# Sums over a partition axis as matmuls with one moving column instead of 64

## The chip, the cores and the metric

The kernel runs on one core of a Trainium2 chip. The metric is the device time in microseconds of one execution, the median of several runs. One execution was also taken by the hardware profiler; its time (3527.42 us) and its span from the first to the last instruction (3525.6 us) are the ones that the rows below add up to.

## The reference

Two layers follow each other on `x` of shape (8, 1024, 128), everything in float32. The first is a gated delta-rule attention with 16 heads (DK = 64, DV = 128); the second is a small feed-forward layer that the change doesn't touch.

```
x = x + layernorm(attn(layernorm(x)))
x = x + layernorm(ffn(layernorm(x)))

attn:  q, k, v = silu(causal_conv(x @ W.T))         per head, 4 taps
       q, k    = v / max(|v|, 1e-6)                 l2 norm over the 64 channels
       S_t     = a_t (S - b_t k k^T S) + k v^T      the recurrence over time
       o       = S_t q_t
       o       = o / sqrt(mean(o * o) + 1e-6)       rms norm over the 128 channels
       out     = o.reshape(...) @ Wo.T
```

The change is in how three sums over channels are made: that of k*k (for the norm of k), that of q*q (for the norm of q) and that of o*o (for the rms norm).

## The kernel before, in words

The sequence of 1024 positions is cut into 16 chunks of 64, and the 16 heads into 8 pairs, which gives `STEPS` = 128 steps. Each step handles one chunk of one head pair for all 8 batch entries at once. The channels of a pair's two heads lie on the two halves of the 128 partitions (`HALF`: partitions 0 to 63 and 64 to 127).

Each step is spread over three bodies of a software pipeline: in one pass the body works on step n (projection, convolution, decay and Gram matrix of the new chunk), on step m = n - 1 (inversion of the triangular system, K and V transposes) and on step l = m - 1 (output, state update, `Wo`). The order of the work on every engine is written out by hand in `sp_body`, `pe_body`, `act_body`, `dve_body` and `pool_body`. Each engine executes its list in order. The engines meet only through semaphores, two for each product: `wait_ge` ahead of a consumer, and a second wait where a buffer is reused. `nc.Fori` repeats the body 125 times; a body is about 24.8 us long.

Sums over the partition axis are done on TensorE: the squares are the stationary operand (loaded by LDWEIGHTS) and a block of ones is the moving one. Before the change the block of ones has 64 columns, so each sum comes out 64 times, and VectorE reads one of the 64 copies (`tiny`, `[:, :, 0:4, 0]`).

- `pe_nk` (L523): squares of k (`sq_kt`), 16 matmuls of 64 rows x 64 weight columns x 64 moving columns. It writes banks 2 and 3; `dve_n2` (L860) reads them.
- `pe_nq` (L533): squares of q, 16 matmuls of the same size, banks 4 and 5; `dve_nqs` (L874) reads them.
- `pe_ms` (L698): squares of o (`osq`), 16 matmuls of 128 rows x 64 weight columns x 64 moving columns, banks 2 and 3; `dve_ro_in` (L882) reads them.

The profile shows each float32 matmul as two records (two LDWEIGHTS and two MATMUL), so 16 matmuls are 32 records.

The order around the three, as far as the steps of the prediction need it. TensorE: `pe_proj` 0 (L502), `pe_u` (L637), `pe_vtr` (L571), `pe_ds` (L687), `pe_o` (L650, L653), `pe_proj` 1, `pe_ktr` (L564), `pe_gram_p` (L554), `pe_ks` (L626), `pe_dec` (L513), **`pe_ms`**, **`pe_nk`**, `pe_proj` 2, `pe_gram_k` (L544), `pe_y`, `pe_wo` (L707), `pe_z`, `pe_proj` 3, `pe_y`, `pe_x` (L595), **`pe_nq`**, `pe_z` (L611). `pe_nk` waits for `ro_in`, the semaphore of `dve_ro_in`, because it reuses the banks of `pe_ms`. VectorE: `dve_conv` 0 (L853), `dve_sub`, `dve_s`, `dve_k`, `dve_p` (L898) between the parts of `dve_conv` 1, `dve_ro_in`, `dve_r` 0 (L953), `dve_n2`, `dve_r2`, `dve_r` 1, `dve_n` (L891), `dve_conv` 2, `dve_z0`, `dve_conv` 3. GpSimd: `pool_lm` (L968), ..., `pool_bn`, `pool_dmn` (L996), ..., `pool_elim` (L1048 to L1054), `pool_nm`, `pool_sg` (L1008), `pool_acc` (L1017). SyncE issues all DMAs in the order of `sp_body`.

Of the kernel before, what the change touches and what calls it, by code (L numbers as in the profile page):

```python
# [18 lines left out]
P = 128  # L19
# [7 lines left out]
C = 64  # L27
# [11 lines left out]
HALF = ((0, 64), (64, 128))  # L39
# [6 lines left out]
K_ID, K_LE, K_GT, K_BD, K_ONE, K_MGT, K_MLE, K_XI = 0, 128, 256, 384, 512, 640, 704, 768  # L46
# [34 lines left out]
def build(nc, x, wtab, wo, wab, hcol, cst, wf, mu, out):  # L81
    with ExitStack() as ctx:
        def sb(name, cols, dt=F32):
            return ctx.enter_context(nc.sbuf_tensor(name, [P, cols], dt))
# [5 lines left out]
        k_all = sb("k_all", K_N)  # L90
# [42 lines left out]
        ps = ctx.enter_context(nc.psum_tensor("ps", [P, 8 * 512], F32))  # L133

        def bank(i, n=1):
            return ps[:, i * 512:(i + n) * 512]

        def kc(o, n=P):
            return k_all[:, o:o + n]
# [297 lines left out]
        sq_kt, sq_qt = half(sq, 0), half(sq, 1)  # L437
        exN, exP = half(ex, 0), half(ex, 1)
        CLASSES = (range(0, 4), range(4, 8))
        r0r1, u_mms, u_oks, s_oks = (r0_ok, r1_ok), (u0_mm, u1_mm), (u0_ok, u1_ok), (s0_ok, s1_ok)  # L440
        osq = BD["KB"]
# [5 lines left out]
        PB = {"dec": 4, "nk": 2, "gk": 2, "nq": 4, "gp": 2, "ktr": 4, "vtr": 4, "y0": 4, "z0": 4, "x": 2, "y1": 4, "z1": 6, "ks": 6, "u": 2, "o": 2, "ds": 6, "ms": 2, "wo": 6}  # L447
# [9 lines left out]
        def other(a):  # L457

            return slice(64 - a, 128 - a)

        def place(cls, a):

            return slice(a, a + 64) if cls == 0 else other(a)

        def blk64(t, b, a):

            return t[a:a + 64, b * C:(b + 1) * C]

        def col64(bk, cls, i, o=0):

            return slice((bk + cls) * 512 + o + i * C, (bk + cls) * 512 + o + (i + 1) * C)
# [8 lines left out]

        def tiny(bk):

            return bank(bk, 2).rearrange("p (g i c) -> p g i c", g=2, c=C)[:, :, 0:4, 0]

        def two(t):

# [30 lines left out]
        def pe_nk(pe, n):  # L517
            pe.wait_ge(sq_k.sem, sq_k.at(n))
            pe.sem_inc(pe_go.sem, 1)
            for i in range(4):  # L520
                for cls in range(2):
                    for a, z in HALF:
                        last = nc.tensor.matmul(ps[place(cls, a), col64(PB["nk"], cls, i)], blk64(sq_kt, CLASSES[cls][i], a),  # L523
                                                k_all[a:z, K_BD + a:K_BD + z], start=True, stop=True)
            last.then_inc(nk_mm.sem, 1)

        def pe_nq(pe, n):
            pe.wait_ge(sq_q.sem, sq_q.at(n))
            pe.sem_inc(pe_go.sem, 1)
            for i in range(4):  # L530
                for h, (a, z) in enumerate(HALF):
                    for e, (c, d) in enumerate(HALF):
                        last = nc.tensor.matmul(ps[c:d, col64(PB["nq"], h, i)], blk64(sq_qt, 2 * i + e, a),  # L533
                                                k_all[a:z, K_BD + a:K_BD + z], start=True, stop=True)
            last.then_inc(nq_mm.sem, 1)

        def pe_gram_k(pe, n):
# [153 lines left out]
        def pe_ms(pe, m):  # L691
            pe.wait_ge(osq_ok.sem, osq_ok.at(m))
            pe.sem_inc(pe_go.sem, 1)
            for i in range(4):
                for h in range(2):
                    for e, (c, d) in enumerate(HALF):
                        o = h * 512 + (2 * i + e) * C
                        last = nc.tensor.matmul(ps[c:d, col64(PB["ms"], h, i)], osq[:, o:o + C], kc(K_ONE, C), start=True, stop=True)  # L698
            last.then_inc(ms_mm.sem, 1)

        def pe_wo(pe, m):
# [154 lines left out]
        def dve_n2(dve, n):  # L856
            dve.wait_ge(nk_mm.sem, nk_mm.at(n))
            if not first(n):
                dve.wait_ge(rv_ln.sem, rv_ln.at(n - 1))
            nc.vector.tensor_scalar(n2.rearrange("p (g k) -> p g k", g=2), tiny(PB["nk"]), EPS_L2 * EPS_L2, None,  # L860
                                    ALU.max).then_inc(n2_ok.sem, 1)
# [8 lines left out]
        def dve_nqs(dve, n):  # L870
            dve.wait_ge(nq_mm.sem, nq_mm.at(n))
            if not first(n):
                dve.wait_ge(ro_in.sem, ro_in.at(n - 1))
            nc.vector.tensor_scalar(nqs.rearrange("p (g k) -> p g k", g=2), tiny(PB["nq"]), EPS_L2 * EPS_L2, EPS_RMS,  # L874
                                    ALU.max, ALU.mult).then_inc(nqs_ok.sem, 1)

        def dve_ro_in(dve, m):
            dve.wait_ge(ms_mm.sem, ms_mm.at(m))
            dve.wait_ge(nqs_ok.sem, nqs_ok.at(m))
            if not first(m):  # L880
                dve.wait_ge(yr_ok.sem, yr_ok.at(m - 1))
            nc.vector.tensor_tensor(ro.rearrange("p (g k) -> p g k", g=2), tiny(PB["ms"]),  # L882
                                    nqs.rearrange("p (g k) -> p g k", g=2), ALU.add).then_inc(ro_in.sem, 1)
# [269 lines left out]
        def pe_body(pe, l, m, n):  # L1153
# [35 lines left out]
            if l is not None:  # L1189
                if m is not None:  # L1190
                    pe.wait_ge(pt_ok.sem, pt_ok.at(m))
                pe_ms(pe, l)
            if n is not None:
                if l is not None:
                    pe.wait_ge(ro_in.sem, ro_in.at(l))
                elif m is not None:
                    pe.wait_ge(pt_ok.sem, pt_ok.at(m))
                pe_nk(pe, n)
                pe.wait_ge(conv[1].sem, conv[1].at(n))
                pe_proj(pe, n, 2)  # L1200
                pe.wait_ge(n2_ok.sem, n2_ok.at(n))
                pe_gram_k(pe, n)
# [19 lines left out]
            if m is not None:  # L1222
                pe_y(pe, m, 1)
                if n is not None:
                    pe.wait_ge(nd_ok.sem, nd_ok.at(n))
                elif l is not None:
                    pe.wait_ge(ro_in.sem, ro_in.at(l))
                else:
                    pe.wait_ge(pt_ok.sem, pt_ok.at(m))
                pe_x(pe, m)  # L1230
                pe.wait_ge(y_ok.sem, y_ok.at(m))
                pe_nq(pe, m)
                if l is not None:
                    pe.wait_ge(yr_ok.sem, yr_ok.at(l))
                else:
                    pe.wait_ge(r0_ok.sem, r0_ok.at(m))
                    pe.wait_ge(r1_ok.sem, r1_ok.at(m))
                pe_z(pe, m, 1)
# [399 lines left out]
```

## Time and profile before

| | |
|---|---|
| median of 3 runs | 3527.26 us (3522.17 to 3527.42) |
| profiled execution: its time, its span | 3527.42 us, 3525.6 us |
| TensorE matmul busy | 2965.5 us (84%) |
| TensorE weight loads busy | 2437.9 us (69%) |
| VectorE busy | 2619.8 us (74%) |
| ScalarE busy | 2691.3 us (76%) |
| GpSimd busy | 2302.2 us (65%) |
| mean granted TensorE clock | 0.977 |

Matmuls are pipelined and the profile models their ends, so their busy time overlaps and a "busy" TensorE isn't one at its peak. The starts are what can be compared: the distance between the starts of neighbouring records is what one of them really costs. The 128 steps fill the span from about 107 to 3325 us; the attention's setup lies ahead of them and the feed-forward layer behind.

### The profile page before, as it was taken

How to read it: one execution, taken by the hardware profiler on the slowest of the kernel's cores; microseconds unless marked ns; L12 is line 12 of the kernel's file. 1: busy time of each engine (PE TensorE's matmuls, PEld its weight loads, DVE VectorE, ACT ScalarE, POOL GpSimd, SP SyncE). 2: the span in 40 equal slices, each digit the busy share in tenths (PEclk: the TensorE clock that was granted, in tenths of full speed). 3: DMA queues.
4: the chain of work that ended last, by engine and by line, in shares of the span. 5: the costliest groups of instructions: out<-in, count | busy, mean ns of one | idle time of the engine just before them, and what ended most of it. 6: DMA issues, size and time to landing. Idle time of an engine off the chain costs nothing. (4 is left out here: it accounts for less than half of the span.)

```text
span 3525.6 us, 203250 instructions
## 1 busy us (share of the span) xinstructions
PE 2965.5 (84%) x82074; PEld 2437.9 (69%) x82074; DVE 2619.8 (74%) x5465; ACT 2691.3 (76%) x5548; POOL 2302.2 (65%) x3558
## 2 busy tenths in 40 slices
PE   5688888888888888888888888888888888888665
PEld 4477777777777777777777777777777777777443
DVE  6677777777777777777777777777777777777453
ACT  2478888888888888888888887888888888878553
POOL 1367667676767667676767667676767667676445
PEclk9799999999999999999999999999999999999877
DMA  2223232333333232333333232333333232323211
GB/s 63 54 58 71 60 74 59 73 62 68 67 64 70 61 74 59 73 62 68 67 64 71 60 74 59 72 63 68 67 64 69 62 74 58 74 61 70 49 32 47
DMA packets 911058, 226.14 MB, mean 64 GB/s; under 512 B 820128, under 2 KB 894112, under 8 KB 911008
## 3 DMA queue, kind: packets, MB, share of 16 engines
q1 hardware_dynamic: 910848, 224.91, 30.4%
q8 instruction: 34, 0.56, 0.1%
q0 software_dynamic: 160, 0.53, 0.0%
q14 instruction: 16, 0.13, 0.0%
HBM read 169.73 MB, written 55.58 MB: 64 GB/s over the span
## 5 line engine op out<-in xcount | busy, mean ns | idle before, releaser
L853 DVE SCALAR_TENSOR_TENSOR cv<-ps,w_kq,cv 128x512 f32<-128x512 f32 x768 | 575.4, 749 | 404.6 <-ACT cv L720 391.0
L853 DVE SCALAR_TENSOR_TENSOR cv<-ps,w_v,cv 128x512 f32<-128x512 f32 x768 | 575.4, 749 | 134.2 <-ACT cv L720 116.1
L1017 POOL TENSOR_TENSOR accT<-accT,X 128x512 f32 (+1 forms) x128 | 164.2, 1283 | 390.9 <-ACT Y L818 390.9
L502 PE MATMUL ps<-xnT,w_kq 128*128 (+1 forms) x1024 | 295.2, 410 | 139.4 <-DVE cv L853 133.0
L1008 POOL TENSOR_TENSOR Sg<-S,tabR 128x512 f32<-128x512 f32 x256 | 408.1, 1613 | 0.0
L766 ACT ACTIVATE Vt<-ps,sc 128x128 f32<-128x128 f32 x1024 | 277.8, 382 | 55.5 <-PE ps L571 55.5
L502 PE MATMUL ps<-xnT,w_v 128*128 (+1 forms) x1024 | 299.6, 414 | 24.0 <-DVE cv L853 20.0
L502 PEld LDWEIGHTS ps<-xnT,w_kq 128*128 128x128 f32 x1024 | 181.4, 191 | 170.5 <-issue 138.9
L953 DVE SCALAR_TENSOR_TENSOR Rr<-ps,sc,Vt 128x128 f32<-128x128 f32 x1024 | 288.0, 343 | 1.4
L968 POOL TENSOR_TENSOR Lm<-k_all,tabP 128x512 f32<-128x512 f32 x256 | 261.3, 1040 | 29.4 <-POOLq L182 29.4
L707 PE MATMUL ps<-wo_s,oo 128*128 128x128 f32 x2048 | 264.3, 283 | 0.0
L720 ACT ACTIVATE cv<-ps,w_kq 128x512 f32<-128x512 f32 x256 | 174.1, 680 | 107.9 <-PE ps L502 107.8
L637 PE MATMUL ps<-Rr,Z 64*64 64x128 f32 x4096 | 253.5, 274 | 1.8 <-issue 1.8
L637 PEld LDWEIGHTS ps<-Rr,Z 64*64 64x64 f32 x4096 | 222.4, 134 | 47.1 <-issue 47.1
L809 ACT ACTIVATE oo<-ps 128x1024 f32<-128x1024 f32 x128 | 131.0, 1023 | 156.0 <-PE ps L653 156.0
L707 PEld LDWEIGHTS ps<-wo_s,oo 128*128 128x128 f32 x2048 | 239.9, 193 | 8.6
L653 PE MATMUL ps<-PT,U 64*64 64x64 f32 x8192 | 217.9, 221 | 27.3 <-PE ps L650 22.6
L1051 POOL TENSOR_TENSOR tmpE<-NS,XT 64x24 f32<-64x24 f32 (+3 forms) x768 | 186.7, 243 | 60.4
L611 PE MATMUL ps<-Y,X 64*64 64x64 f32 x8192 | 176.3, 221 | 55.0 <-DMA X<-scrX 30.2
L502 PEld LDWEIGHTS ps<-xnT,w_v 128*128 128x128 f32 x1024 | 173.2, 189 | 66.6 <-issue 35.9
L977 POOL TENSOR_TENSOR sc<-tabP,sc 128x8 f32<-128x8 f32 x128 | 26.1, 204 | 294.6 <-DVE sc L868 294.6
L1054 POOL TENSOR_TENSOR XT<-XT,tmpE 64x24 f32<-64x24 f32 (+3 forms) x768 | 178.2, 232 | 60.2
(197 smaller groups left out, 8201.6 us busy)
## 6 DMA issues: line engine op xcount, KB each, us to landing
ex<-scrG SPq DMA_DIRECT2D x256, 128.0 KB
scrN<-Nd SPq DMA_DIRECT2D x256, 128.0 KB, 2.6
Z<-scrZ SPq DMA_DIRECT2D x256, 128.0 KB, 3.2
X<-scrX SPq DMA_DIRECT2D x512, 64.0 KB
w_kq<-wtab SPq DMA_DIRECT2D x128, 132.0 KB, 2.2
w_v<-wtab SPq DMA_DIRECT2D x128, 132.0 KB, 2.5
wo_s<-wo SPq DMA_DIRECT2D x128, 128.0 KB, 2.8
NS<-scrN SPq DMA_DIRECT2D x128, 64.0 KB, 2.6
```

What stands on the lines that cost most here:

```text
L502: last = nc.tensor.matmul(pj[:, 4 * g:4 * g + 4, 0:CW], w[:, (j % 2) * P:(j % 2 + 1) * P], xnT3[:, 4 * g:4 * g + 4, bass.ds((n % NC) * C, ...
L611: last = nc.tensor.matmul(ps[a:z, col64(PB["z1" if l else "z0"], cls, i)], BD["X" if l else "X0"][q, b * C:(b + 1) * C], BD["Y"][q, b * C: ...
L637: last = nc.tensor.matmul(ps[a:z, col128(PB["u"], g, i)], blk64(BD["Z"], b, a), unit(Rr, b)[a:z], start=True, stop=True)
L653: last = nc.tensor.matmul(o_cols(h ^ cls, b, d), U[a:z, b * P + d:b * P + d + 64], blk64(BD["PT"], b, a), start=False, stop=(b == NB - 1))
L707: last = nc.tensor.matmul(ps[:, col128(PB["wo"], h, i)], oo[:, h * 512 + i * P:h * 512 + (i + 1) * P], wo_s[:, h * D:(h + 1) * D], start=T ...
L766: last = nc.scalar.activation(unit(Vt, b), unit(ps, 4 * PB["vtr"] + b), ACT.Copy, scale=rv[:, b:b + 1])
L853: nc.vector.scalar_tensor_tensor(cv4[:, j], pj[:, :, k:k + C], tap(j, k), cv4[:, j], ALU.mult, ALU.add).then_inc(conv[j].sem, 1)
L953: last = nc.vector.scalar_tensor_tensor(unit(Rr, b), ps[:, col128(PB["ks"], g, i)], cr[:, b:b + 1], unit(Vt, b), ALU.mult, ALU.add)
L968: last = nc.gpsimd.tensor_tensor(v3(Lm, i), over(kc(o, C), NB, C), tabP3[:, bass.ds(n, 1), 0:8].rearrange("p o b -> p b o").to_broadcast([ ...
L1008: nc.gpsimd.tensor_tensor(half(Sg, g).rearrange("p (b v) -> p b v", b=4), half(S, g).rearrange("p (b v) -> p b v", b=4), gam, ALU.mult).th ...
L1051: nc.gpsimd.tensor_tensor(t, NB8[:, :, c:8, k:c].rearrange("g u i o -> g u o i").to_broadcast([64, 2, c, r]), XB8[:, :, 0:c, k:c].to_broad ...
L1054: nc.gpsimd.tensor_tensor(XB8[:, :, 0:c, c:8], XB8[:, :, 0:c, c:8], t, ALU.add).then_inc(elim.sem, 1)
```

## The change

The moving block of ones is cut to one column in all three sums. `pe_nk` keeps its 16 matmuls. `pe_nq` and `pe_ms` also use weights of 128 columns where they had two of 64: 8 matmuls each in place of 16, of 64 rows x 128 weight columns in `pe_nq` and of 128 rows x 128 weight columns in `pe_ms`. The results of a bank lie next to each other, so `tiny` reads four neighbouring columns of each bank. Waits, semaphores and the order of the work stay.

```
 def tiny(bk):
-    return bank(bk, 2).rearrange("p (g i c) -> p g i c", g=2, c=C)[:, :, 0:4, 0]
+    return bank(bk, 2).rearrange("p (g n) -> p g n", g=2)[:, :, 0:4]
...
 def pe_nk(pe, n):
...
-    last = nc.tensor.matmul(ps[place(cls, a), col64(PB["nk"], cls, i)], blk64(sq_kt, CLASSES[cls][i], a),
-                            k_all[a:z, K_BD + a:K_BD + z], start=True, stop=True)
+    last = nc.tensor.matmul(ps[place(cls, a), (PB["nk"] + cls) * 512 + i:(PB["nk"] + cls) * 512 + i + 1],
+                            blk64(sq_kt, CLASSES[cls][i], a), k_all[a:z, K_BD + a:K_BD + a + 1],
+                            start=True, stop=True)
...
 def pe_nq(pe, n):
...
     for i in range(4):
         for h, (a, z) in enumerate(HALF):
-            for e, (c, d) in enumerate(HALF):
-                last = nc.tensor.matmul(ps[c:d, col64(PB["nq"], h, i)], blk64(sq_qt, 2 * i + e, a),
-                                        k_all[a:z, K_BD + a:K_BD + z], start=True, stop=True)
+            last = nc.tensor.matmul(ps[:, (PB["nq"] + h) * 512 + i:(PB["nq"] + h) * 512 + i + 1],
+                                    sq_qt[a:z, i * P:(i + 1) * P], k_all[a:z, K_BD + a:K_BD + a + 1], start=True, stop=True)
...
 def pe_ms(pe, m):
...
-    for i in range(4):
-        for h in range(2):
-            for e, (c, d) in enumerate(HALF):
-                o = h * 512 + (2 * i + e) * C
-                last = nc.tensor.matmul(ps[c:d, col64(PB["ms"], h, i)], osq[:, o:o + C], kc(K_ONE, C), start=True, stop=True)
+    for h in range(2):
+        for i in range(4):
+            last = nc.tensor.matmul(ps[:, (PB["ms"] + h) * 512 + i:(PB["ms"] + h) * 512 + i + 1],
+                                    osq[:, h * 512 + i * P:h * 512 + (i + 1) * P], kc(K_ONE, 1), start=True, stop=True)
```

## Rows read from the trace of the kernel before

**Rows 1.** Windows view: stretch and length, busy time of each engine, granted clock, DMA.
```profile
1000.00:2000.00 1000.00, 875.19 (x25531) 727.42 (x25525) 776.24 (x1489) 812.61 (x1698) 694.12 (x1096) 1.00 0.32 66
```
**Rows 2.** Waits from 1000 to 2000 us: total us, times, longest.
```profile
PE ps L513 <- POOL Lm L968: 4.5, 20, 0.4
```
**Rows 3.** Groups by line and shape, 1000 to 2000 us.
```profile
L882 DVE TENSOR_TENSOR sc<-ps,sc 128x8 f32<-128x8 f32 x40 | 6.7, 166 | 7.1 <-PE ps L698 5.6
```
**Rows 4.** Waits of SyncE's queue over the whole span.
```profile
SPq L1090 <- DVE Nd L891: 4.4, 4, 2.6
```
**Rows 5.** Timeline of one step: start us, us, engine, line, tiles, count [idle before].
```profile
2001.53 1.02 ACT L809 ACTIVATE oo<-ps 128x1024 f32<-128x1024 f32 x1 [1.16 <-PE ps L653]
...
2003.21 2.03 POOL L968 TENSOR_TENSOR Lm<-k_all,tabP 128x512 f32<-128x512 f32 x2
2003.36 0.64 ACT L844 ACTIVATE XB<-XT 64x256 f32<-64x256 f32 x1
...
2004.11 0.59 SPq L1109 DMA_DIRECT2D scrX<-XB  x1
...
2005.27 0.68 DVE L898 TENSOR_TENSOR PT<-ps,ex 128x512 f32<-128x512 f32 x1
...
2005.39 1.09 PE L513 MATMUL ps<-Lm,k_all 64*64 64x256 f32 x16 [0.21 <-POOL Lm L968]
...
2006.42 1.15 PE L698 MATMUL ps<-k_all,KB 128*64 128x64 f32 x32
...
2007.62 0.17 DVE L882 TENSOR_TENSOR sc<-ps,sc 128x8 f32<-128x8 f32 x1 [0.22 <-PE ps L698]
2007.79 1.12 DVE L953 SCALAR_TENSOR_TENSOR Rr<-ps,sc,Vt 128x128 f32<-128x128 f32 x4
...
2007.93 0.69 PE L523 MATMUL ps<-k_all,sq 64*64 64x64 f32 x32 [0.36 <-DVE sc L882]
...
2008.84 0.15 DVE L860 TENSOR_SCALAR sc<-ps 128x8 f32<-128x8 f32 x1
...
2009.86 1.04 POOL L996 TENSOR_TENSOR ex<-ex,sc 128x512 f32<-128x512 f32 x1
...
2010.99 0.69 DVE L891 TENSOR_TENSOR Nd<-ps,ex 128x512 f32<-128x512 f32 x1 [0.67 <-POOL ex L996]
...
2012.12 1.29 SPq L1090 DMA_DIRECT2D scrN<-Nd  x2
...
2016.70 0.69 PE L533 MATMUL ps<-k_all,sq 64*64 64x64 f32 x32 [0.33 <-ACT Y L781]
2017.13 0.59 PEld L611 LDWEIGHTS ps<-Y,X 64*64 64x64 f32 x32
...
2018.31 0.19 POOL L1048 COPY XT<-NS 64x14 f32<-64x14 f32 x1 [1.49 <-DMA NS<-scrN]
...
2019.02 1.07 PE L502 MATMUL ps<-xnT,w_kq 128*128 x4 [1.15 <-DVE cv L853]
```
**Rows 6.** Timeline, weight loads of one `pe_proj` 1: its first two.
```profile
2001.40 0.30 PEld L502 LDWEIGHTS ps<-xnT,w_kq 128*128 128x128 f32 x2
```
**Rows 7.** Timeline, weight loads of `pe_wo` with float32 weights of 128 columns.
```profile
2010.79 1.86 PEld L707 LDWEIGHTS ps<-wo_s,oo 128*128 128x128 f32 x16
```
**Rows 8.** Timeline, TensorE of the setup and of a later step.
```profile
19.90 1.97 PE L322 MATMUL ps<-k_all,NM 128*128 128x128 f32 x8 [3.72 <-DVE NM L240]
21.80 3.60 PE L329 MATMUL ps<-cv,xnT 128*64 128x16 f32 x64
...
2021.91 1.09 PE L571 MATMUL ps<-k_all,sv 128*128 128x128 f32 x8
```
**Rows 9.** Minimum, median and maximum ns of single records of L698.
```profile
L698 PEld LDWEIGHTS ps<-k_all,KB x4096: 132/138/228, 165.9 to 3322.9; 128*64 128x64 f32 x196
L698 PE MATMUL ps<-k_all,KB x4096: 221/222/367, 165.9 to 3322.9; 128*64 128x64 f32 x196
```
**Rows 10.** Timeline, TensorE matmuls at the end of `pe_o`.
```profile
2001.01 0.47 PE L653 MATMUL ps<-PT,U 64*64 64x64 f32 x19
```

## The prediction

> **What bounds the kernel now.** I read the windows view first, to see whether any engine is full in the steady part. None is: of 1000 us, TensorE shows 875 busy, weight loads 727, VectorE 776, ScalarE 813 and GpSimd 694, at a granted clock of 1.00 [rows 1]. So a step is a chain of waits across engines, and work on TensorE is worth something only where it lies on that chain. The list of waits says where such places can be. `pe_dec` (L513) waits for GpSimd's `Lm` in 20 of 40 steps [rows 2], and the groups by line show that VectorE's L882 was kept idle 7.1 us over 40 steps (0.18 us a step) by `pe_ms` (L698) [rows 3]. For `pe_nk` and `pe_nq` there is no such idle time on the side of their readers. Then I followed one step in the timeline [rows 5], with 2000 left off the times:
>
> - `Lm` ends at 3.21 + 2.03 = 5.24, `pe_dec` starts at 5.39, ends at 6.48; `pe_ms` runs from 6.42 to 7.57; L882 starts at 7.62. Nothing is idle between these for any other reason.
> - L882 releases VectorE's L953 (7.79 to 8.91) and TensorE's `pe_nk` (7.93 to 8.62). L860 starts at 8.84, when L953 is done; `pe_nk` has been done for 0.2 us. From L860 the way goes through two small instructions to GpSimd's L996 (9.86 to 10.90), and VectorE's L891 (10.99 to 11.68) waits 0.67 us for it. All of this moves one for one with the end of `pe_ms`.
> - The DMA L1090 that carries L891's result off starts at 12.12, 0.44 us after L891 ended. The waits of SyncE's queue say why: it waited for L891 only 4 times in 128 [rows 4], so SyncE itself was late. Its queue runs without a stop from L1109 (4.11), which waits for ScalarE's L844 (3.36 to 4.00). An unhindered issue behind its releaser takes 0.11 us, as L1109 behind L844 does. So L891 has 0.44 - 0.11 = 0.33 us of slack.
> - From L1090 the way goes on through DMAs, `pool_elim` (L1048 at 18.31), and GpSimd's list to the next `Lm` and the next `pe_dec`. In the timeline GpSimd works on from L1048 to `Lm` with no pause longer than its own waits inside `pool_elim`.
>
> Two rings follow. The short ring is `pe_ms`, L891, L1090, `pool_elim`, `Lm`, `pe_dec`, `pe_ms`: one `pe_ms` in one step, with 0.33 us to spare. A second short ring goes through ScalarE and L898: L898 ends at 5.95 and `pe_ms` starts at 6.42, 0.47 later, some 0.35 beyond a hand-over. The long ring has nothing to spare: `pe_ms`, L891, the convolutions, `pe_proj` 0 (L502 at 19.02), `pe_o`, ScalarE's L809 (1.53, one step on 26.2), L844, SyncE's queue, L1090 of the next step, `pool_elim`, `Lm`, `pe_dec`. It takes two steps and holds one `pe_ms`. So a delay X in each `pe_ms` costs X/2 a step while the long ring binds, and X - 0.33 a step once the short ring does. The larger of the two counts.
>
> **The cost of each edit.** What matters is what limits a stream of small float32 matmuls: the moving columns, of which the change removes 63 of 64, or the weight loads, which it leaves as they are (`pe_nk`) or makes 128 columns wide (`pe_nq`, `pe_ms`). The rows on weight loads:
>
> - Two loads of 128 columns at the head of L502 take 0.30 us in all, 0.19 of it the length of one [rows 6]. The second starts 0.11 us after the first, before any matmul has streamed. At L707 sixteen of them take 1.86, so they are (1.86 - 0.19)/15 = 0.111 us apart [rows 7].
> - The setup has the shape in question: L329 streams only 16 columns past weights of 64. 64 records take 3.60 us, at most 56 ns each [rows 8], and they alternate between two column halves, so a half needs 112 ns per record. So with 16 columns in place of 64 nearly nothing is saved. The load is the limit, and it costs about 0.85 ns per column.
>
> `pe_ms`: now 32 loads of 64 columns on two halves that work side by side, 31 gaps of 30 ns, last start 0.93 after the first. After: 16 loads of 128 columns, and these fill the whole array, so nothing runs side by side. The last matmul starts 16 x 0.110 = 1.76 us after the first load. Its own length falls from 222 ns [rows 9] by what 63 columns cost, some 0.05. X = 1.76 - 0.93 - 0.05 = +0.78 us, from 1.15 to about 1.93. Bounds from rows: 0.107 to 0.118 us a load gives X = 0.73 to 0.91.
>
> The page "TensorE: Matmul & The Clock Gate" of the Trainium skill ("Back-to-back issue gap") puts a matmul of 1 to 64 columns at a floor of about 25 ns. By that floor alone sixteen records would take 0.4 us, and `pe_ms` would get shorter; this is the rival "faster" below. The 0.11 us between the two loads [rows 6] speak against it.
>
> `pe_nk`: the same 32 loads of 64 columns on four quarters of the array. It runs at (0.69 - 0.22)/31 = 15 ns per record now, 60 per quarter, against 56 for the load alone. It gets shorter by 0.05 (the last matmul) to 0.1 us. L860 waits for L953 and not for it: gain 0. If L953 weren't there, 0.1 us.
>
> `pe_nq`: 16 loads of 128 columns on two row halves side by side, 8 x 0.110 = 0.88 us to the last start, where it is 0.69 - 0.22 = 0.47 now. The four quarters of `pe_nk` load side by side at 15 ns a record, so I take it that two row halves do too; if not, 1.76. What follows, L611, needs another division of the array. The last matmul of `pe_o` starts at 1.01 + 0.47 - 0.22 = 1.26 [rows 10] and the first load of L502 behind it at 1.40; between `pe_nq` and L611, which now divide it alike, there is no such gap. So L611 starts 0.41 + 0.14 = 0.5 to 0.6 us later. Behind L611 TensorE stands idle 1.15 us, until VectorE's last convolution step lets L502 go. Part of that is the loop's branch and the issue behind the wait, which come after L611 in any case; I take half of the 1.15 as cover, and that hides the delay, just. Price: 0. Uncovered, each further 0.1 us would cost up to 0.1 a step.
>
> The page "TensorEngine Tiling (Array Packing)" ("Key Properties") says that a change of tiling mode drains TensorE. The 0.14 us gap [rows 10] agrees; by the rule, the edit to `pe_nq` adds one such drain a step and `pe_ms`, which already stood between two others, adds none.
>
> `tiny` reads 8 values in another stride: 0.17 us for L882 either way, priced at nothing.
>
> **Sum.** Long ring: 0.78/2 = +0.39 a step. Short ring: 0.78 - 0.33 = +0.45 a step. The short one decides. 125 passes of the loop give +56 us; the bodies outside it, where nothing covers a delay, about 3 x 0.78 = +2. The profiled execution took 3527.4 us (span 3525.6), 0.2 from the median of 3527.26. Forecast: 3527.4 + 58 = 3585 us. Own range: X of 0.73 to 0.91 gives +0.40 to +0.58 a step, 3579 to 3602.
>
> **The rivals.**
>
> - *Passed on in full.* SyncE's or another slack isn't there once things shift: 125 x 0.78 + 2 = +100, 3627 us. For it: the path from `pe_ms` to L891 is rigid. Against: the 0.33 us in each step. Chance 0.11.
> - *Row halves load in turn in `pe_nq`.* L611 comes 1.4 us later, 0.8 beyond its cover: (0.45 + 0.8) x 125 = +156, 3685 us. Against it: the 15 ns of `pe_nk`. Chance 0.05.
> - *The clock.* Fewer moving columns could take TensorE to 1.2 GHz in the steps, where every phase nearly doubles as L322 against L571. The four matmul groups of rows 5 on the rings alone (1.09 + 1.15 + 0.69 + 1.07 = 4.0 us) would grow by (1.97/1.09 - 1) x 4.0 = 3.2 us a step, to over 3900 us. The setup ran L329 at that level. Chance 0.03.
> - *No change.* A load of 128 columns hides half its 0.11 us when no stream lies behind it, 55 ns apart: `pe_ms` stays at 16 x 0.055 = 0.88 to the last start, X = -0.10, long ring -0.05 a step, 3521 us. For it: transposes at L571 are a stream that also loads 128 columns. Against: rows 6 and 7. Chance 0.08.
> - *Faster.* The moving columns are the limit and loads cost nearly nothing: then `pe_ms` shrinks to under 0.7 us. It decides as soon as 16 loads take less than 0.7 us, 45 ns each. What it can give is capped: VectorE was idle only 0.18 to 0.22 us ahead of L882, so the long ring gains 0.1 a step: 3514 us. Against: L329 with its 16 columns. Chance 0.05.
>
> **How the numbers follow.** The forecast has 0.68. Slower by over 0.2% (7 us, about what runs of this kernel can tell) is the sum of it and the first three: 0.87. Within 0.2%: 0.08. Faster: 0.05. The range takes in the forecast's own range and the rival that passes the delay on, and downwards the case in which only half of X arrives at the rings (+0.2 a step, 3552): 3552 to 3634. Outside stay both cases without loss, the clock and the row halves, 0.2 together.
>
> **What the changed profile would show.** `pe_ms` with 16 records over 1.85 to 2.0 us, loads 0.11 apart; L882's idle time up from 0.2 to about 0.5 a step or more; `pe_nq` with 16 records over about 1.05 us and L611 starting 0.14 behind its last; `pe_nk` at 0.6 to 0.65; a step of 25.2 us where it was 24.7 to 24.8; SyncE now waiting for L891 in nearly every step ahead of L1090. I am wrong in the first place if the sixteen loads of `pe_ms` are less than 0.1 us apart, and in the second if the step grows by 0.78 or by under 0.3.

## The result and the profile after

The changed kernel takes 3726.5 us (median of 4 runs, 3717.5 to 3733.6) where the kernel before takes 3527.3. The ratio is 1.0569, 95% interval 1.0545 to 1.0592: slower by 199 us, more than three times the forecast 58 us. The direction was as forecast, but the range (3552 to 3634 us) doesn't hold the time, and a mechanism that the prediction gave a chance of 0.03 makes up most of the loss. Ratios leave out an execution that lies more than 1.5% above the fastest of its kernel, which below is one of `narrow1`.

I read the windows first again: the steady part as a whole, then seven steps, each cut at the start of `pe_ms` (now L696). The columns are: stretch and length, busy time and count of TensorE, weight loads, VectorE, ScalarE and GpSimd, granted clock, DMA share, GB/s.

```profile
1000.00:2000.00 1000.00, 917.83 (x22694) 773.38 (x22695) 725.23 (x1401) 758.30 (x1587) 651.81 (x1026) 0.94 0.30 62
...
1937.92:1964.24 26.32, 24.25 (x604) 20.28 (x600) 19.16 (x38) 19.87 (x43) 17.79 (x29) 0.94 0.30 62
1964.24:1992.22 27.98, 25.88 (x600) 21.87 (x600) 19.25 (x38) 20.08 (x43) 17.55 (x28) 0.88 0.29 59
1992.22:2018.55 26.33, 24.20 (x600) 20.36 (x601) 19.10 (x38) 20.02 (x43) 17.00 (x27) 0.94 0.30 63
2018.55:2044.01 25.46, 22.96 (x601) 19.30 (x601) 19.43 (x38) 20.37 (x43) 16.36 (x27) 1.00 0.32 65
2044.01:2070.42 26.41, 24.32 (x604) 20.31 (x600) 19.24 (x38) 19.69 (x43) 17.57 (x29) 0.94 0.29 61
2070.42:2096.72 26.30, 24.20 (x600) 20.56 (x600) 19.03 (x38) 20.00 (x43) 17.73 (x28) 0.94 0.31 63
2096.72:2121.95 25.23, 22.80 (x600) 19.30 (x601) 18.87 (x38) 20.09 (x43) 16.34 (x27) 1.00 0.32 66
```

Before, this stretch of 1000 us had a clock of 1.00 [rows 1]; now it has 0.94, although TensorE's busy time rose from 875 to 918 us. Over the whole span it is 0.922 for 0.977. These steps fall into three kinds, and the clock names them: 25.2 to 25.5 us at 1.00, 26.3 to 26.4 us at 0.94, 28.0 us at 0.88. Over the whole loop 35 steps hold no stretch at the lower level, 66 hold one and 23 two, counted in the trace's record of the clock. Only the first kind is the step of the forecast (25.2 us). Each further part of a step at the lower level costs 1.1 to 1.7 us.

The next windows cut up the step at 0.88 (the 0.15 us ahead of the second one are left out).

```profile
1964.24:1968.24 4.00, 3.62 (x55) 3.14 (x55) 3.27 (x11) 3.41 (x7) 0.57 (x2) 1.00 0.58 149
1968.39:1971.80 3.41, 3.41 (x72) 3.29 (x69) 2.67 (x7) 3.11 (x5) 2.77 (x4) 0.50 0.45 105
1971.80:1978.60 6.80, 5.69 (x158) 4.77 (x156) 4.21 (x9) 4.13 (x13) 2.58 (x7) 1.00 0.27 44
1978.60:1982.00 3.40, 3.38 (x16) 2.47 (x18) 0.40 (x1) 2.10 (x4) 2.85 (x9) 0.51 0.00 0
1982.00:1992.22 10.22, 9.63 (x308) 8.04 (x304) 8.56 (x13) 7.19 (x17) 8.68 (x8) 1.00 0.22 38
```

It has two stretches at half of 2.4 GHz, that is at 1.2. The first follows `pe_ms` and `pe_nk` (the step starts with `pe_ms`), the second follows `pe_nq`. So it is throughout: between 400 and 3200 us the changed kernel has 96 stretches at the lower level, 76 of which begin with the end of `pe_nk` or up to 1.5 us after it, and the other 20 begin 1.1 to 1.4 us after the end of `pe_nq`. The kernel before has none in this time. TensorE's timeline shows what it had done before the second, what that one costs, and the same place one step later at full clock:

```profile
1976.44 1.06 PE L533 MATMUL ps<-k_all,sq 64*128 64x1 f32 x16 [0.33 <-ACT Y L780]
1977.43 0.69 PE L611 MATMUL ps<-Y,X 64*64 64x64 f32 x32
1978.62 2.15 PE L502 MATMUL ps<-xnT,w_kq 128*128 x4 [0.50 <-DVE cv L852]
1980.70 2.61 PE L637 MATMUL ps<-Rr,Z 64*64 64x128 f32 x32
...
1992.25 1.92 PE L696 MATMUL ps<-k_all,KB 128*128 128x1 f32 x16
1994.52 0.64 PE L523 MATMUL ps<-k_all,sq 64*64 64x1 f32 x32 [0.35 <-DVE sc L881]
1995.09 1.58 PE L502 MATMUL ps<-xnT,w_v 128*128 x4
...
2006.56 1.17 PE L502 MATMUL ps<-xnT,w_kq 128*128 x4 [0.50 <-DVE cv L852]
2007.66 1.96 PE L637 MATMUL ps<-Rr,Z 64*64 64x128 f32 x32
```

L502 takes 2.15 us for 1.17 and L637 2.61 for 1.96: 1.6 us in two groups, and the step is longer by about as much than those with one such stretch (28.0 for 26.3 us).

A step at full clock is, in contrast, what the prediction described. The lines that answer to [rows 5]:

```profile
2014.49 2.04 POOL L967 TENSOR_TENSOR Lm<-k_all,tabP 128x512 f32<-128x512 f32 x2
...
2017.45 1.07 PE L513 MATMUL ps<-Lm,k_all 64*64 64x256 f32 x16
...
2018.58 1.92 PE L696 MATMUL ps<-k_all,KB 128*128 128x1 f32 x16
...
2020.53 0.17 DVE L881 TENSOR_TENSOR sc<-ps,sc 128x8 f32<-128x8 f32 x1 [0.65 <-PE ps L696]
...
2020.84 0.64 PE L523 MATMUL ps<-k_all,sq 64*64 64x1 f32 x32 [0.35 <-DVE sc L881]
...
2023.91 0.69 DVE L890 TENSOR_TENSOR Nd<-ps,ex 128x512 f32<-128x512 f32 x1 [0.67 <-POOL ex L995]
...
2024.63 1.28 SPq L1089 DMA_DIRECT2D scrN<-Nd  x2
```

`pe_ms` takes 1.92 us where it took 1.15, `pe_nk` 0.64 for 0.69, `pe_nq` 1.06 for 0.69. VectorE's wait ahead of L881 (L882 before) is 0.65 us for 0.22. The DMA L1089 now starts 0.03 us after L890 ended, where it was late by 0.44: its slack is used up (the prediction had taken 0.11 us for the hand-over). SyncE's waits over the span say the same; there were 4 of them before [rows 4].

```profile
SPq L1089 <- DVE Nd L890: 78.8, 126, 3.7
```

### The profile page after: what moved, and what is told of

Read it like the earlier page. It is cut to its first block and busy times, and to the rows that moved or that the text cites. A ratio compares the mean times of both kernels' runs of the same rounds, so it can differ in the third digit from the quotient of the medians.

```text
span 3725.1 us, 195058 instructions
## 1 busy us (share of the span) xinstructions
PE 3292.6 (88%) x77978; PEld 2742.6 (74%) x77978; DVE 2605.8 (70%) x5465; ACT 2677.6 (72%) x5548; POOL 2301.4 (62%) x3558
## 5 line engine op out<-in xcount | busy, mean ns | idle before, releaser
L502 PE MATMUL ps<-xnT,w_kq 128*128 (+1 forms) x1024 | 325.7, 442 | 74.6 <-DVE cv L852 69.0
L502 PE MATMUL ps<-xnT,w_v 128*128 (+1 forms) x1024 | 335.2, 453 | 15.2 <-DVE cv L852 15.0
L1007 POOL TENSOR_TENSOR Sg<-S,tabR 128x512 f32<-128x512 f32 x256 | 333.8, 1323 | 0.0
L976 POOL TENSOR_TENSOR sc<-tabP,sc 128x8 f32<-128x8 f32 x128 | 26.3, 206 | 497.5 <-DVE sc L867 497.5
L706 PE MATMUL ps<-wo_s,oo 128*128 128x128 f32 x2048 | 305.6, 309 | 1.2 <-issue 1.2
L967 POOL TENSOR_TENSOR Lm<-k_all,tabP 128x512 f32<-128x512 f32 x256 | 277.2, 1102 | 30.5 <-POOLq L182 30.5
L706 PEld LDWEIGHTS ps<-wo_s,oo 128*128 128x128 f32 x2048 | 280.8, 220 | 14.5 <-issue 1.7
L696 PEld LDWEIGHTS ps<-k_all,KB 128*128 128x128 f32 x2048 | 240.6, 193 | 58.7 <-issue 58.7
L637 PEld LDWEIGHTS ps<-Rr,Z 64*64 64x64 f32 x4096 | 238.1, 141 | 54.5 <-issue 54.5
L502 PEld LDWEIGHTS ps<-xnT,w_kq 128*128 128x128 f32 x1024 | 184.1, 200 | 126.0 <-issue 93.2
L637 PE MATMUL ps<-Rr,Z 64*64 64x128 f32 x4096 | 269.1, 284 | 1.9 <-issue 1.9
L696 PE MATMUL ps<-k_all,KB 128*128 128x1 f32 x2048 | 248.3, 251 | 5.9 <-ACT KB L802 2.1
L585 PEld LDWEIGHTS ps<-Z,NM 64*64 64x64 f32 x8192 | 187.4, 166 | 78.6 <-issue 78.6
L585 PE MATMUL ps<-Z,NM 64*64 64x64 f32 x8192 | 213.2, 255 | 29.2 <-DVE Z L941 28.1
```

The costliest lines, as they stand in the source:

```text
L502: last = nc.tensor.matmul(pj[:, 4 * g:4 * g + 4, 0:CW], w[:, (j % 2) * P:(j % 2 + 1) * P], xnT3[:, 4 * g:4 * g + 4, bass.ds((n % NC) * C, ...
L585: last = nc.tensor.matmul(ps[place(cls, a), col64(PB["y1" if l else "y0"], cls, i)], blk64(BD["NM"], b, a), blk64(BD["Z"], b, a), start=Tr ...
L637: last = nc.tensor.matmul(ps[a:z, col128(PB["u"], g, i)], blk64(BD["Z"], b, a), unit(Rr, b)[a:z], start=True, stop=True)
L696: last = nc.tensor.matmul(ps[:, (PB["ms"] + h) * 512 + i:(PB["ms"] + h) * 512 + i + 1], osq[:, h * 512 + i * P:h * 512 + (i + 1) * P], kc( ...
L706: last = nc.tensor.matmul(ps[:, col128(PB["wo"], h, i)], oo[:, h * 512 + i * P:h * 512 + (i + 1) * P], wo_s[:, h * D:(h + 1) * D], start=T ...
L967: last = nc.gpsimd.tensor_tensor(v3(Lm, i), over(kc(o, C), NB, C), tabP3[:, bass.ds(n, 1), 0:8].rearrange("p o b -> p b o").to_broadcast([ ...
```

## The experiments

Theory A: a small part of the loss is the longer chain of weight loads, the large part is the lower clock, brought on where TensorE loads weights and moves almost no columns. Theory B: the whole loss is the longer chain, with `pe_nq` in it, and the lower clock only accompanies it. The first kernel, `wide64`, tells these apart, and the three after it show which of the three sums is at work.

**64 moving columns again, weights as in the change** (`wide64`).

```
-    last = nc.tensor.matmul(ps[:, q:q + 1], osq[:, h * 512 + i * P:h * 512 + (i + 1) * P], kc(K_ONE, 1), ...)
+    last = nc.tensor.matmul(ps[:, q:q + 64], osq[:, h * 512 + i * P:h * 512 + (i + 1) * P], kc(K_ONE, 64), ...)
```
(The diff is against the changed kernel. `pe_nq` likewise, `pe_nk` and `tiny` as in the kernel before.)

> The weight layout of the change (128 columns in the sums of q*q and o*o), but all three sums keep 64 moving columns. Theory A (a small part of the loss is the longer chain of weight loads, the large part is that TensorE's granted clock falls where almost no column moves): pe_ms again takes 1.9 to 2.0 us, the step grows to 25.2 us, the granted clock stays at 0.97 to 0.98, time 3580 to 3590 us. Theory B (the whole loss is the longer chain, pe_nq's part of it above all, and the lower clock is only seen because TensorE waits more): the time is that of the changed kernel, 3715 to 3735 us.

Measured: 3597.8 us, ratio 1.0191 (1.0174 to 1.0208), clock 0.975. The windows view of its steady part and its groups of `pe_ms` and its reader:

```profile
1000.00:2000.00 1000.00, 912.05 (x23802) 764.13 (x23801) 750.43 (x1467) 796.58 (x1661) 682.13 (x1064) 1.00 0.32 65
```
```profile
L696 PE MATMUL ps<-k_all,KB 128*128 128x64 f32 x640 | 79.0, 277 | 0.1
L696 PEld LDWEIGHTS ps<-k_all,KB 128*128 128x128 f32 x640 | 74.4, 191 | 16.0 <-issue 16.0
...
L881 DVE TENSOR_TENSOR sc<-ps,sc 128x8 f32<-128x8 f32 x40 | 6.7, 167 | 29.4 <-PE ps L696 29.4
```

The groups of `pe_ms` are as long as in the changed kernel (79.0/40 = 1.98 us, weight loads 74.4/40 = 1.86 us), and the chain with them. With columns moving, the clock is 1.00 again, and the time 129 us less. Theory B falls: 69 us are the longer chain, and 129 us come with the missing moving columns, at a lower clock. The clock's own share may be a few us more, as `pe_ms` is 0.06 us shorter with one column. What TensorE is busy with looks alike in both, 912 and 918 us.

**Only the sum of o*o changed** (`ms1`: the diff of `pe_ms` alone, results 64 columns apart so that `tiny` stays).

> Only the sum of o*o is changed (8 matmuls, 128 weight columns, 1 moving column); the other two are as before. Theory A: the chain gives +58 us, and this edit holds the longest stretch without moving columns, so the clock falls in part of the steps: 3600 to 3690 us, clock 0.93 to 0.96. Theory B: without pe_nq's part the time is 3585 us at an unchanged clock of 0.97 to 0.98.

Measured: 3670.7 us, 1.0394 (1.0377 to 1.0412), clock 0.94 over the span. As theory A has it: with 64 moving columns and the same weights (`ms_wide64`, below) it takes 3593.6 us, and the 77 us above that are the clock's. Its stretches at the lower level, 64 between 400 and 3200 us, begin within 1.6 us of the start of `pe_nk`, which follows `pe_ms`.

**Only the sum of q*q changed** (`nq1`).

> Only the sum of q*q is changed (8 matmuls, 64 rows x 128 weight columns, 1 moving column). Theory A: pe_nq takes 1.06 us, hidden ahead of pe_proj 0; the clock stays or falls seldom: 3525 to 3560 us. Theory B: pe_nq's 0.5 us a step isn't hidden: 3590 us or more at an unchanged clock.

Measured: 3598.5 us, 1.0199 (1.0182 to 1.0216), clock 0.953. The time is 38 us above what theory A allowed (3525 to 3560 us) and is the one of theory B (3590 us or more), but its clock isn't the unchanged one of theory B. Theory A had the cause and not the size: `pe_nq` alone brings the clock down often. Between 400 and 3200 us there are 45 stretches at the lower level, all behind `pe_nq` (1.1 to 2.0 us after its end), and the steps without one are as long as before (24.8 us). Steady part:

```profile
1000.00:2000.00 1000.00, 901.31 (x24294) 748.15 (x24292) 760.86 (x1467) 794.41 (x1662) 675.68 (x1064) 0.97 0.32 65
```

The pair `wide64` and `ms_wide64` below says the same. They differ in the width of `pe_nq` at 64 moving columns and take 3597.8 and 3593.6 us. So some 65 of the 70 us are the clock's.

**Only the sum of k*k changed** (`nk1`).

> Only the sum of k*k is changed (16 matmuls as before, 1 moving column for 64). Both theories: pe_nk gets 0.05 us shorter off the chain, 3520 to 3532 us; theory A allows up to 3550 us if 0.5 us with almost no moving column is enough to bring the clock down in some steps.

Measured: 3528.9 us, 0.9996 (0.9987 to 1.0006), clock 0.974. As expected; alone, this edit neither gains nor takes the clock down (no stretch at the lower level between 400 and 3200 us). Beside the other edits the clock does fall right behind `pe_nk` (`ms_wide64_rest1`, below).

**Only the sum of o*o in the wide layout, 64 moving columns** (`ms_wide64`).

> Only the sum of o*o gets weights of 128 columns, with all 64 moving columns kept; the sums of k*k and q*q are as before. If pe_nq's longer stream is fully hidden, this takes the time of the kernel with both in the wide layout, 3598 us (step 25.25 us). If pe_nq's length has a part in it, it lies between the kernel before and that one: 3570 to 3590 us. Clock 0.975 in either case.

Measured: 3593.6 us, 1.0171 (1.0148 to 1.0193), clock 0.977. Its `pe_ms` is as long as that of `wide64`:

```profile
L696 PE MATMUL ps<-k_all,KB 128*128 128x64 f32 x640 | 79.2, 277 | 0.1
```

`pe_nq`'s longer stream is hidden but for some 4 us. The intervals of the two ratios overlap (1.0174 to 1.0208 in `wide64`), so even these aren't certain.

**One moving column, weights as before** (`narrow1`).

```
-    last = nc.tensor.matmul(ps[c:d, col64(PB["ms"], h, i)], osq[:, o:o + C], kc(K_ONE, C), start=True, stop=True)
+    last = nc.tensor.matmul(ps[c:d, q:q + 1], osq[:, o:o + C], kc(K_ONE, 1), start=True, stop=True)
```
(`pe_nk` and `pe_nq` likewise.)

> All three sums with 1 moving column, but weights of 64 columns as before (16 matmuls each). Theory A (the clock falls for lack of moving columns, whatever the chain is): no delay on the chain, pe_ms 1.0 to 1.1 us, but low stretches in part of the steps at about 1.2 us each: 3540 to 3620 us, clock 0.94 to 0.97. Rival (the clock falls because of the 128-column loads, not because of the missing moving columns): no low stretch, 3515 to 3528 us, clock 0.975.

Measured: 3642.7 us (3597 to 3687 over four runs, 3597 to 3649 without the highest), ratio 1.0239 (1.0169 to 1.0308), clock 0.927. Its runs lie so far apart that the ratio, made without the highest, is below that of the medians. The lowest is still 59 us above the highest of the kernel before (3538 us). So the clock fell as theory A had it, and more often than it expected (3540 to 3620 us, clock 0.94 to 0.97).

```profile
1000.00:2000.00 1000.00, 886.16 (x24561) 741.10 (x24560) 748.69 (x1440) 775.09 (x1633) 666.27 (x1045) 0.94 0.31 64
```

No load is wider than before and no group is longer at full clock (`pe_ms` 1.10 us, `pe_nq` and `pe_nk` 0.64), and still the kernel is slower. It has 98 stretches at the lower level between 400 and 3200 us, 61 behind `pe_ms` and `pe_nk` and 37 behind `pe_nq`. The rival, that the wide loads bring the clock down, falls. Taking away the moving columns is enough.

**32 moving columns, weights as before** (`narrow32`, the same edit with 32 for 1).

> All three sums with 32 moving columns and weights of 64 columns as before. The loads set the pace (27 to 30 ns per record in pe_ms), so pe_ms gets at most 0.1 us shorter and VectorE's wait with it: 3518 to 3528 us if the clock holds at 0.975; 3530 to 3590 us if half of the moving columns is already too few.

Measured: 3529.0 us, 1.0003 (0.9989 to 1.0016), clock 0.974. With 32 columns the clock holds. The groups say what half of the columns saves, first the kernel before, then `narrow32`:

```profile
L698 PE MATMUL ps<-k_all,KB 128*64 128x64 f32 x1280 | 46.1, 225 | 0.0
```
```profile
L699 PE MATMUL ps<-k_all,KB 128*64 128x32 f32 x1280 | 45.0, 224 | 0.0
...
L699 PEld LDWEIGHTS ps<-k_all,KB 128*64 128x64 f32 x1280 | 40.6, 138 | 15.4 <-issue 15.4
```

`pe_ms` needs 45.0/40 = 1.13 us with 32 columns, 46.1/40 = 1.15 with 64. The loads (40.6 us either way) set the pace, as the prediction took from [rows 6 to 8].

**The squares of o in bfloat16** (`ms_bf16`: `osq` and the ones are bfloat16 tiles; the computation loses precision there).

> The squares of o and the ones are stored as bfloat16, everything else is as before: one record per matmul in place of two, shorter loads and streams, so pe_ms takes about 0.4 us in place of 1.15. The squares lose precision; the computation is otherwise the same. By the rings, the gain is capped by what VectorE waits ahead of the sum of o*o (0.2 us a step, half of it on the two-step ring): 3505 to 3520 us if the clock holds. If the shorter stream takes the clock down, 3530 to 3600 us.

Measured: 3527.1 us, 0.9995 (0.9983 to 1.0008), clock 0.975. None of the gain that was expected (3505 to 3520 us) came.

```profile
L702 PE MATMUL ps<-oneb,osqb 128*64 128x64 bf16 x640 | 17.7, 199 | 0.0
L702 PEld LDWEIGHTS ps<-oneb,osqb 128*64 128x64 bf16 x640 | 13.2, 112 | 15.4 <-issue 15.4
L886 DVE TENSOR_TENSOR sc<-ps,sc 128x8 f32<-128x8 f32 x40 | 6.3, 159 | 0.1
```

`pe_ms` shrank to 0.44 us and VectorE's wait ahead of its reader is gone, yet the time stays. So a ring that holds `pe_ms`, as the prediction's long one, doesn't set the step of the kernel before by itself. Another of the same length could still hold it up, and the next two runs ask whether the one with `pe_ms` has slack.

**6 and 12 of the 16 matmuls of `pe_ms` run twice** (`ms_plus6`, `ms_plus12`).

```
-    for i in range(4):
-        for h in range(2):
-            for e, (c, d) in enumerate(HALF):
+    for t in [*range(6), *range(16)]:
+        i, h, e = t // 4, t // 2 % 2, t % 2
+        c, d = HALF[e]
```

> The kernel before, with the first 6 of the 16 matmuls of the sum of o*o run twice: pe_ms gets 12 records or 0.36 us longer in each step, with the same shapes. Theory of the prediction (a two-step ring without slack passes on half of any delay): +0.18 us a step, +23 us, 3552 us. Rival (the kernel before is bound by a one-step ring through ScalarE that holds no pe_ms, and the ring with pe_ms has 0.30 us of slack to it): +0.06 us a step, +8 us, 3537 us.

> The same with 12 matmuls run twice: pe_ms gets 0.72 us longer with the shapes of before. Both theories: 0.72 - 0.30 = +0.42 us a step, +53 us, 3582 us, clock 0.975. If the step grows less than with one long stream of 128-column loads (+0.49 us for 0.79 us), the width of the loads would have a cost of its own.

Measured: 3538.3 us, 1.0024 (1.0014 to 1.0034), and 3575.6 us, 1.0124 (1.0103 to 1.0146), clock 0.977 and 0.974. From the groups of `ms_plus6`, then of `ms_plus12`:

```profile
L698 PE MATMUL ps<-k_all,KB 128*64 128x64 f32 x1760 | 60.1, 224 | 0.0
...
L882 DVE TENSOR_TENSOR sc<-ps,sc 128x8 f32<-128x8 f32 x40 | 6.7, 167 | 12.7 <-PE ps L698 12.7
```
```profile
L698 PE MATMUL ps<-k_all,KB 128*64 128x64 f32 x2240 | 74.1, 223 | 0.1
```

`pe_ms` is 60.1/40 = 1.50 us, +0.35 a step, and costs 8 us, not the 23 of the two-step ring. The second run adds 0.70 us a step in `pe_ms` (74.1/40 = 1.85) and costs 46 us, 0.37 a step over 125 steps. If a delay costs nothing up to some slack and all of what is above, the slack is 0.28 us a step by the first (8 us are 0.07 a step) and 0.33 by the second. `ms_wide64` (+0.83, 65 us, 0.52 a step) gives 0.31. Within the intervals, all three fit 0.3 us.

**The change with only `pe_ms` back at 64 moving columns** (`ms_wide64_rest1`).

> The changed kernel with one thing undone: the sum of o*o keeps its weights of 128 columns but moves 64 columns again; the sums of k*k and q*q move 1. If each low stretch of the clock costs about 1.2 to 1.4 us and only pe_nq is left to bring them on (49 of them in the kernel with pe_nq alone changed): 3594 + 65 = 3650 to 3665 us, clock 0.95. If the clock is back in full: 3595 us.

Measured: 3660.9 us, 1.0379 (1.0358 to 1.0400), clock 0.955. Of the changed kernel's 3726.5 us, 66 come from the missing columns of `pe_ms`; the 67 above `ms_wide64` come from those of `pe_nq` and `pe_nk` together. The sum is that of `nq1`, but `pe_nq` isn't alone at work, as was expected: between 400 and 3200 us 18 stretches at the lower level follow `pe_nq`, and 25 follow `pe_ms` with its 64 moving columns and `pe_nk` with one. Here is one of these:

```profile
1174.36:1177.77 3.41, 3.41 (x68) 2.46 (x66) 2.09 (x8) 2.42 (x6) 2.56 (x4) 0.50 0.47 111
```
```profile
1171.13 2.00 PE L697 MATMUL ps<-k_all,KB 128*128 128x64 f32 x16
1173.48 0.64 PE L522 MATMUL ps<-k_all,sq 64*64 64x1 f32 x32 [0.35 <-DVE sc L882]
1174.05 1.89 PE L501 MATMUL ps<-xnT,w_v 128*128 x4
```

In `wide64`, where `pe_nk` and `pe_nq` move 64 columns beside the same `pe_ms`, there is none, and in `nk1`, where it moves one behind a `pe_ms` with weights of 64 columns, there is none either. The wide `pe_ms` at 64 columns with `pe_nk` alone at one wasn't run, and how much of the 67 us is `pe_nk`'s can't be told from these runs.

**`pe_ks` ahead of `pe_gram_p` in the kernel before** (`ks_first`), to find out which ring does set its step.

```
                 pe_ktr(pe, m)
+                pe_ks(pe, m)
...
                 pe_gram_p(pe, m)
-                pe_ks(pe, m)
```

> None of the three sums is touched: the kernel before with pe_ks moved ahead of pe_gram_p in TensorE's list, so that it runs while ScalarE still squares o, and pe_gram_p ends earlier. ScalarE's silu of k waits for both. Theory (the kernel before is bound by a one-step ring through ScalarE: squares of o, pe_gram_p and pe_ks, silu of k, table load, exp, ..., back to the squares of o): the wait of 0.75 us ahead of silu of k shrinks by 0.15 to 0.2 us and the step with it, 3500 to 3515 us. Rival (the ring through SyncE's queue and pe_ms of the prediction binds, which holds pe_gram_p and pe_ks only through pe_dec, which waits for GpSimd anyway): no change, 3524 to 3533 us.

Measured: 3526.8 us, 0.9999 (0.9991 to 1.0008). The theory's gain (3500 to 3515 us) didn't come. Waits from 1000 to 2000 us, first before, then with `pe_ks` first:

```profile
ACT sl L737 <- PE ps L626: 30.6, 40, 0.8
...
ACT sc L826 <- DVE sc L860: 0.5, 2, 0.3
```
```profile
ACT sl L737 <- PE ps L626: 15.7, 24, 0.9
...
ACT sc L826 <- DVE sc L860: 8.5, 39, 0.3
ACT sl L737 <- issue: 7.5, 16, 0.5
```

ScalarE's wait ahead of its silu of k fell from 30.6 to 23.2 us (15.7 and 7.5), and that ahead of L826, which waits for VectorE, rose from 0.5 to 8.5 us. What was saved at one place was waited for at the next. The ring through ScalarE isn't the only one that binds. With `ms_bf16`, which took away VectorE's wait and not ScalarE's, it leaves two rings of nearly one length as the likely case, which isn't shown. Both edits together weren't tried, so what sets the 24.8 us of the kernel before stays open.

## Why the prediction was wrong

The step that failed is the one that gave the clock. The prediction took the granted clock of before, 1.00 in the steady part, into every term of the sum. It named a fall of the clock as a rival at a chance of 0.03, and priced it only as a clock that is low throughout (over 3900 us). The clock fell in part of the steps, behind `pe_ms` with `pe_nk` and behind `pe_nq`: +129 us, shown by `wide64`, and each stretch at the lower level cost 1.1 to 1.7 us, where the rival had 3.2 us in every step. One row could have raised the chance: L329, 64-column loads with 16 moving columns, stayed at the lower level, though its 64 records follow each other without a gap [rows 8]. It shows no fall, as L322 ahead of it, behind an idle stretch of 3.72 us, ran at that level already. Also, the level is read there from durations alone (L322 against L571). The clock column has 1.00, as the trace's record of the clock has no entry before 78.8 us:

```profile
21.80:25.30 3.50, 3.50 (x65) 3.49 (x64) 2.62 (x17) 1.21 (x2) 0.00 (x0) 1.00 0.41 119
```

Point by point:

- *Weight loads, not moving columns, pace small float32 matmuls.* Right. The sixteen loads of `pe_ms` are (1.86 - 0.19)/15 = 0.111 us apart, as in `pe_wo` [rows 7]. X was forecast at +0.78, and is 1.92 - 1.15 = +0.77 us.
- *`pe_nk` gains nothing.* Right for its length (0.05 us shorter) and for the edit by itself (3528.9 us). Beside the other edits the clock falls right behind it, even where `pe_ms` moves 64 columns (`ms_wide64_rest1`); what that costs in the changed kernel wasn't measured by itself.
- *`pe_nq` is hidden.* Right for its length (1.05 us forecast, 1.06 measured, some 4 us of time). Its sixteen loads take 1.00 us in all, so the row halves do load side by side, and that rival falls. Wrong as a price of 0, since its missing columns cost some 65 us alone. The edit also divides the array anew twice a step and not once, as the prediction has it: `pe_nq` (64*128) stands between `pe_x` and L611 (64*64 both). The change ahead of it falls where TensorE waits 0.33 us for L780 anyway.
- *0.33 us of slack, the rest passed on one for one.* Right: `ms_plus6`, `ms_plus12` and `ms_wide64` give 0.28 to 0.33. Steps without a stretch at the lower level grew by 0.4 us (median 25.2 for 24.8, forecast 0.45), and the wide layout with 64 moving columns costs 65 to 69 us for the forecast 58. Passed on in full, the delay would have cost 100.
- *The long ring.* Wrong. It would have passed on half of any delay and given something back for a shorter `pe_ms`; `ms_plus6` and `ms_bf16` show neither. It didn't decide the forecast, as the short ring's term was the larger. VectorE's 7.1 us of idle time ahead of L882 were put down to `pe_ms` as a whole, where the line has 5.6 for it [rows 3].
- *The issue floor as the rival "faster".* Wrong, as forecast: loads of 128 columns stay 0.11 us apart with one moving column.

The page "TensorE: Matmul & The Clock Gate" of the Trainium skill ("Part 1: The HAM clock gate") says that the clock is set by how busy the PE has been. Read with the profile's busy time, that would have the clock of the changed kernel hold, as TensorE is busy for 918 us where it was for 875. The measurement decides: 0.94 for 1.00. The same page of the Trainium skill ("LDWEIGHTS (loading the stationary operand)") says that the time of a weight load follows its columns and not its rows. The traces agree: a load of 128 columns takes 191 ns with 128 rows (L696 of `wide64`, above) and 187 with 64:

```profile
L532 PEld LDWEIGHTS ps<-k_all,sq 64*128 64x128 f32 x624 | 39.0, 187 | 17.2 <-issue 17.2
```

No kernel here beats the one before; `nk1`, `narrow32`, `ms_bf16` and `ks_first` equal it.

## What to carry to other kernels

Moving columns that hid behind weight loads were free here, and dropping them was not: with 1 for 64 the clock fell in many of the steps, with 32 for 64 it held. Before cutting the moving side of a group, compare the distance between its weight loads with that between its matmuls; where the two were alike, the cut gained nothing. After such a cut, look at the granted clock step by step, not at the busy share, which rose here while the clock fell. And test such cuts together: the cut in `pe_nk` cost nothing alone, and beside other changes the clock fell right behind it.

## What the runs showed of the hardware that I had not expected

- A kernel can run at 0.94 of its clock with TensorE shown busy for 918 of 1000 us, and at 1.00 with 912, when the only difference is 1 or 64 moving columns in three of the 22 groups of matmuls in a step (and where their results lie).
- The fall comes in part of the steps only, so steps of one loop take 25.2, 26.3 or 28.0 us, and whole runs of `narrow1` range from 3597 to 3687 us where those of the kernel before keep within 0.6%.
